# Node features in PSUM banks of their own, one piece ahead of the mask turns, in the first attention layer's lead-in

## The chip, the cores and the metric

The kernel runs on one core of one Trainium2 chip. The metric is the device time of one execution in microseconds (us). TensorE (PE) does matrix products and transposes, VectorE (DVE) and ScalarE (ACT) elementwise work, GpSimd (POOL) gathers, and SyncE (SP) issues most of the DMAs. PE writes its results to PSUM, eight banks of 512 fp32 values a partition here called bank 0 to bank 7. ACT and DVE read them from there.

## What is computed

A graph of N = 3125 nodes with 64 features and E = 53125 edges passes through four residual blocks, each followed by a layer norm. The last block is three graph attention layers in a row:

```python
x = _layernorm(x + _L0_gnn_ref(x, edge_index, edge_attr_8, ...))   # edge MLP, summed by destination
x = _layernorm(x + _L1_gnn_ref(edge_index, edge_type_9, x, ...))   # relations, mean by destination
x = _layernorm(x + _L2_gnn_ref(x, L2_gnn_weight, src, dst, edge_type_16))
x = _layernorm(x + _L3_gnn_ref(x, edge_index, ...))                # three of these, relu between:
def _gat_conv(x, src, dst, W, a_src, a_dst, b, n_nodes):
    h = x @ W
    e = (h @ a_src)[src] + (h @ a_dst)[dst]
    e = jnp.where(e > 0, e, NEG_SLOPE * e)
    m = jax.ops.segment_max(e, dst, num_segments=n_nodes)
    ex = jnp.exp(e - m[dst])
    s = jax.ops.segment_sum(ex, dst, num_segments=n_nodes)
    out = jax.ops.segment_sum((ex / (s[dst] + 1e-16))[:, None] * h[src], dst, num_segments=n_nodes)
    return out + b
```

## The kernel before

Nodes lie in 25 blocks of 128 (BLOCKS), five blocks to a chunk (CHUNK). The attention layers are computed densely: a 3200 by 3200 matrix of pair counts is cut into 25 pieces of 5 by 5 blocks (PIECE = 3200 columns on 128 partitions). Layer n = 0 also makes an additive mask from the counts, 0 where a pair has an edge and -1e30 where not, transposed, since the maximum over sources needs destinations on the partitions.

Each engine has its own program, written out in order, and the engines meet at semaphores. The lead-in of layer 0 is the five pieces before the layer's main loop starts. For each piece c (or m) it takes these steps:

- PE `turn_X` transposes five blocks of X into bank 4 (spilling into bank 5), L2086. ACT `copy_XT_chunk` copies them to SBUF, L953.
- PE `make_h` multiplies them by the weights into bank 6, L2096. ACT `copy_h_chunk` copies the result, L959. DVE `columns` takes the attention columns from it, L1598 to L1602.
- DVE `find_present` waits for the piece's counts from DRAM (`raw_in` on SP, L587). On a piece of the diagonal it adds the identity, L1565. It then writes 1 where a count is positive, L1567.
- PE `turn_mask` transposes the 25 blocks of that into banks 4 to 7, L2069. ACT and DVE `scale_mask` each scale a part of it into SBUF, L946 and L1574. SP `mask_out` stores it to DRAM, L602.
- PE `turn_as` turns the source column of five blocks into rows in bank 4, L2104. ACT `copy_as_row` copies them, L965.
- DVE `largest_in_piece` adds those rows to the piece's mask and takes the maximum, five operations and five accumulator reads, L1587.

All PE steps share banks 4 to 7. So each of them calls `banks_free()`, which waits until every earlier result in these banks has been read: the copies of X, h and the rows, and both halves of the scaling. PE's order for a piece is `turn_X`, `make_h`, `turn_mask`, `turn_as`, and ACT's order is the same. DVE's order is `find_present(m)`, `columns(m)`, `largest_in_piece(m - 1)`, `scale_mask(m)`, and a last `largest_in_piece(4)` after the loop. SP issues `raw_in(0)` and then for each piece `raw_in(m + 1)`, `diagonal_out(m)` on diagonal pieces, and `mask_out(m)`. It waits at each for what the transfer needs, so `raw_in(m + 2)` stands behind `mask_out(m)`.

Just ahead of the lead-in DVE runs the third layer norm: the variance (L1441), a wait for ACT's square root (L798), a reciprocal (L1443), and seven products that write X (L1446), for which `turn_X` waits. Behind the lead-in DVE computes `dst_columns(0, 0)` (L1650 to L1655) from the maxima, and the main loop begins, in which DVE shifts (L1665), weighs (L1680) and goes on with the other mask pieces, and PE sums (L2145). Banks 0 to 3 are used by the stage before the layer norm and by `sum_group` in the main loop. In the lead-in they lie idle.

Of the kernel before, what the change touches and what calls it, by code (L numbers as in the profile page):

```python
# [27 lines left out]
N, F, E, NREL, NTYPE = 3125, 64, 53125, 9, 16  # L28
P = 128
# [32 lines left out]
def gnn_kernel(nc, x, ints, prev_dst, attr_t, w0_pq, w0_attr, w0_out, w1, b1, w2, w3, w3_t, a3, b3, out):  # L62
# [17 lines left out]
    with ctx:  # L80
# [242 lines left out]
        def pieces_by(m):  # L323

            return m + (CHUNK - 1) * (m // BLOCKS)

        def last_of_layer(m):

# [457 lines left out]
        def _(act):  # L786
# [163 lines left out]
            def copy_XT_chunk(n, c):  # L950

                act.wait_ge(S("xT_psum"), 3 * len(XG) + n * CHUNK + c + 1)
                A.activation(xt_area[0:F, c % 2 * CHUNK * P:(c % 2 + 1) * CHUNK * P],  # L953
                             bank(4, 0, CHUNK * P, F), ACT.Relu if n else ACT.Copy).then_inc(S("xT"), 1)

            def copy_h_chunk(n, c):

                act.wait_ge(S("gh_psum"), n * CHUNK + c + 1)
                A.activation(blocks_of(node_hs[n % 2], c, F + 2), bank(6, 0, CHUNK * (F + 2)), ACT.Copy)\  # L959
                    .then_inc(S("gh"), 1)  # L960

            def copy_as_row(n, c):

                act.wait_ge(S("gas_psum"), n * CHUNK + c + 1)
                A.activation(blocks_of(as_rows[n % 2], c, P), bank(4, 0, CHUNK * P), ACT.Copy)\  # L965
                    .then_inc(S("gas_row"), 1)

            def copy_dst_rows(n, c):
# [6 lines left out]
            def copy_out_T(n, c):  # L975
# [4 lines left out]
                             bank(c % 2 * 2, 0, 1024, F + 1).rearrange("p (a w) -> p a w", a=2)[:, :, 0:320],  # L980
                             ACT.Copy).then_inc(S("gout_T"), 1)

            for n in range(3):
                for c in range(CHUNK) if n == 0 else (CHUNK - 1,):
                    copy_XT_chunk(n, c)
                    copy_h_chunk(n, c)
                    if n == 0:
                        scale_mask(c)
                    copy_as_row(n, c)
                copy_dst_rows(n, 0)  # L990
                for c in range(CHUNK):
                    for q in range(CHUNK):
                        m = (n * CHUNK + c) * CHUNK + q
                        for b in range(q * CHUNK, (q + 1) * CHUNK):
                            t = (n * CHUNK + c) * BLOCKS + b
                            act.wait_ge(S("gshifted"), t + 1)
                            A.activation(w_slot(t), w_slot(t), ACT.Relu, bias=node_col(n, 3)[:, b:b + 1])\  # L997
                                .then_inc(S("gclamped"), 1)
                            if last_of_layer(m):
                                act.wait_ge(S("gclamped"), t + 1)  # L1000
                                A.activation(w_slot(t), w_slot(t), ACT.Exp, scale=-1.0).then_inc(S("gexp"), 1)
                        if n == 0 and c < CHUNK - 1:
                            scale_mask(m + CHUNK)
                        if not last_of_layer(m):
                            act.wait_ge(S("gclamped"), CHUNK * (m + 1))
                            A.activation(w_group(m), w_group(m), ACT.Exp, scale=-1.0).then_inc(S("gexp"), 1)  # L1006
                        if c < CHUNK - 1 and q == 4:
                            copy_dst_rows(n, c + 1)
                        if c and q == 1:
                            copy_out_T(n, c - 1)  # L1010
                        if c and n < 2:
                            if q == 2:
                                copy_XT_chunk(n + 1, c - 1)
                                copy_h_chunk(n + 1, c - 1)
                            if q == 3:
                                copy_as_row(n + 1, c - 1)
                copy_out_T(n, CHUNK - 1)
# [4 lines left out]
        def _(dve):  # L1022
# [408 lines left out]
            link(V.tensor_scalar(col(10), col(10), 1.0, None, ALU.max))  # L1431
            V.reciprocal(col(11), col(10))
            link(V.tensor_copy(col(12), av[:, :, F]))
            def layer_norm(n):

                link(V.tensor_reduce(col(0), xv(nA[:, :]), axis=AX.X, op=ALU.add))
                link(V.tensor_scalar(col(0), col(0), 1.0 / F, None, ALU.mult))
                link(V.tensor_tensor(xv(nA[:, :]), xv(nA[:, :]),
                                     col(0).unsqueeze(2).to_broadcast([P, BLOCKS, F]), ALU.subtract))
                link(V.tensor_tensor(nB[:, :], nA[:, :], nA[:, :], ALU.mult))  # L1440
                V.tensor_reduce(col(1), xv(nB[:, :]), axis=AX.X, op=ALU.add).then_inc(S("ln_var"), 1)  # L1441
                dve.wait_ge(S("ln_std"), n + 1)
                link(V.reciprocal(col(3), col(2)))  # L1443
                for q, nb in enumerate(XG):
                    b = slice(4 * q, 4 * q + nb)
                    V.tensor_tensor(xv(X[:, :])[:, b, :], xv(nA[:, :])[:, b, :],  # L1446
                                    col(3)[:, b].unsqueeze(2).to_broadcast([P, nb, F]), ALU.mult)\
                        .then_inc(S("ln_done"), 1)
                dve.wait_ge(S("ln_done"), (n + 1) * len(XG))
# [109 lines left out]
            def find_present(m):  # L1559

                c, q = m // CHUNK, m % CHUNK
                dve.wait_ge(S(f"raw_in{m % 2}"), 16 * (m // 2 + 1))
                if c == q:
                    d = raw(m).rearrange("p (a w) -> p a w", w=P)[:, ::CHUNK + 1, :]
                    link(V.tensor_tensor(d, d, ident[:, :].unsqueeze(1).to_broadcast([P, CHUNK, P]), ALU.add))  # L1565
                reached(dve, S("mask_psum"), m)
                V.tensor_scalar(present, raw(m), 0.0, None, ALU.is_gt).then_inc(S("present"), 1)  # L1567

            def scale_mask(m):

# [128 lines left out]
            dve.wait_ge(S("w_in"), 16 * 20)  # L1699
            for n in range(3):  # L1700
                if n == 0:
                    for m in range(CHUNK):
                        find_present(m)
                        columns(n, m)
                        if m:
                            largest_in_piece(m - 1)
                        scale_mask(m)
                    largest_in_piece(CHUNK - 1)
                else:
                    largest_head(n, 0)  # L1710
# [43 lines left out]
        def _(pe):  # L1754
# [307 lines left out]
            def turn_mask(m):  # L2062

                pe.wait_ge(S("present"), m + 1)
                banks_free()
                for d in range(CHUNK):
                    for b in range(CHUNK):
                        at = (b * CHUNK + d) * P
# [7 lines left out]
            def turn_X(n, c):  # L2076

                if n:
                    pe.wait_ge(S("gat_done"), (n - 1) * CHUNK + c + 1)
                else:  # L2080
                    pe.wait_ge(S("ln_done"), 3 * len(XG))
                banks_free()
                source = nA if n else X
                for b in range(CHUNK):
                    at = (c * CHUNK + b) * F
                    i = T.transpose(bank(4, b * P, (b + 1) * P, F), source[:, at:at + F], ident[:, :])  # L2086
                i.then_inc(S("xT_psum"), 1)
                rows_done["xT"] += 1

            def make_h(n, c):  # L2090

                pe.wait_ge(S("xT"), 3 * len(XG) + n * CHUNK + c + 1)
                banks_free()
                for b in range(CHUNK):
                    at = (c % 2 * CHUNK + b) * P
                    i = T.matmul(bank(6, b * (F + 2), (b + 1) * (F + 2)), xt_area[0:F, at:at + P],  # L2096
                                 w3_sb[:, n * (F + 2):(n + 1) * (F + 2)], start=True, stop=True)
                i.then_inc(S("gh_psum"), 1)
                rows_done["gh"] += 1
# [8 lines left out]
            def turn_as(n, c):  # L2108

                pe.wait_ge(S("gcols"), n * CHUNK + c + 1)  # L2110
                banks_free()
                rows_from(4, blocks_of(node_col(n, 0), c)).then_inc(S("gas_psum"), 1)
                rows_done["gas_row"] += 1

            def turn_dst(n, c):
# [18 lines left out]
            def sum_group(n, c, q):  # L2134
# [6 lines left out]
                for b in range(q * CHUNK, (q + 1) * CHUNK):  # L2141
# [6 lines left out]
                                     start=b == 0, stop=b == BLOCKS - 1)  # L2148
                    i.then_inc(S("gsummed"), 1)

            for n in range(3):
                for c in range(CHUNK) if n == 0 else (CHUNK - 1,):
                    turn_X(n, c)
                    make_h(n, c)
                    if n == 0:
                        turn_mask(c)
                    turn_as(n, c)
# [68 lines left out]
```

## Time and profile before

| | us |
|---|---|
| median of 3 runs | 2557.02 |
| lowest, highest | 2549.42, 2557.90 |
| the profiled execution | 2556.55 |
| its span, first to last instruction | 2554.7 |
| lead-in, from the first transpose of X (1529.07) to the last maximum (1595.74) | 66.7 |

| engine | busy us | share of the span |
|---|---|---|
| DVE | 2181.8 | 85% |
| PE | 1586.9 | 62% |
| ACT | 1046.7 | 41% |
| POOL | 930.7 | 36% |

The shares are averages over stages that differ much. What the lead-in costs has to be read from its own stretch. In rows of the timeline, the first number is the start in us from the span's start and the second the length of the merged instructions; the brackets at the end give the engine's idle time just before and what ended it.

### The profile page before, as it was taken

How to read it: one execution, taken by the hardware profiler on the slowest of the kernel's cores; microseconds unless marked ns; L12 is line 12 of the kernel's file. 1: busy time of each engine (PE TensorE's matmuls, PEld its weight loads, DVE VectorE, ACT ScalarE, POOL GpSimd, SP SyncE). 2: the span in 40 equal slices, each digit the busy share in tenths (PEclk: the TensorE clock that was granted, in tenths of full speed). 3: DMA queues.
4: the chain of work that ended last, by engine and by line, in shares of the span. 5: the costliest groups of instructions: out<-in, count | busy, mean ns of one | idle time of the engine just before them, and what ended most of it. 6: DMA issues, size and time to landing. Idle time of an engine off the chain costs nothing. (4 is left out here: it accounts for less than half of the span.)

```text
span 2554.7 us, 41535 instructions
## 1 busy us (share of the span) xinstructions
PE 1586.9 (62%) x10225; PEld 1022.3 (40%) x10280; DVE 2181.8 (85%) x5618; ACT 1046.7 (41%) x1562; POOL 930.7 (36%) x952
## 2 busy tenths in 40 slices
PE   2048788776896945555555545566665777746675
PEld 2036666655552333333333334343342333323332
DVE  4879888776788499898999984998988999989997
ACT  2013333222201233333333322766664666746664
POOL 3767777777221077777777700000000000000000
PEclk8558778555655856565556665787877788868878
DMA  5312222221000422223222324555453444444431
GB/s 144 91 28 49 46 47 47 44 43 35 1 0 19 187 78 78 78 77 103 77 78 77 102 86 141 187 189 182 159 186 120 154 142 141 129 141 154 141 103 51
DMA packets 126755, 251.31 MB, mean 98 GB/s; under 512 B 66066, under 2 KB 83411, under 8 KB 123739
## 3 DMA queue, kind: packets, MB, share of 16 engines
q1 hardware_dynamic: 98395, 220.10, 25.8%
q0 software_dynamic: 28160, 28.89, 5.8%
q8 instruction: 83, 1.36, 0.2%
q14 instruction: 117, 0.96, 0.1%
HBM read 165.87 MB, written 83.01 MB: 97 GB/s over the span
## 5 line engine op out<-in xcount | busy, mean ns | idle before, releaser
L1517 DVE TENSOR_SCALAR arena<-iota_bf,arena 128x128 bf16<-128x128 bf16 x2200 | 384.1, 291 | 32.2 <-PE PS L2039 30.5
L2145 PE MATMUL PS<-arena,node_h 128*65 128x320 f32 x1000 | 336.3, 500 | 90.7 <-DVE arena L1680 90.6
L997 ACT ACTIVATE arena<-arena,node_cols 128x640 f32<-128x640 f32 x375 | 300.2, 827 | 199.2 <-DVE arena L1665 199.2
L737 POOL DMA_INDIRECT late<-rel_rows,idx_ring x260 | 261.7, 1006 | 175.6 <-DMA rel_rows<-arena 96.6
L1665 DVE SCALAR_TENSOR_TENSOR arena<-arena,node_cols 128x640 f32<-128x640 f32 x375 | 304.7, 880 | 7.6 <-ACT arena L971 3.9
L737 POOL DMA_INDIRECT late<-src_rows,idx_ring x260 | 257.8, 991 | 90.5 <-issue 78.4
L2035 PE MATMUL PS<-zero_pairs,ident_bf 128*128 128x384 bf16 (+1 forms) x276 | 114.9, 535 | 234.8 <-issue 142.1
L2145 PEld LDWEIGHTS PS<-arena,node_h 128*65 128x65 f32 x1000 | 156.5, 161 | 258.4 <-DVE arena L1680 102.6
L1680 DVE TENSOR_TENSOR arena<-arena 128x3200 f32<-128x3200 f32 x72 | 251.1, 3487 | 0.2 <-issue 0.2
L2145 PE MATMUL PS<-arena,late 128*65 128x320 f32 x500 | 177.3, 522 | 65.8 <-DVE arena L1680 65.7
L1006 ACT ACTIVATE arena<-arena 128x3200 f32<-128x3200 f32 x72 | 206.5, 2868 | 1.7
L873 ACT ACTIVATE late<-PS 128x512 bf16<-128x512 bf16 x110 | 65.7, 597 | 316.2 <-PE PS L1883 316.2
L1870 PE MATMUL PS<-zero_bf,late 128*128 128x296 bf16 (+1 forms) x220 | 81.3, 370 | 165.4 <-DVE late L1387 104.5
L1874 PE MATMUL PS<-xt_area,late 128*128 128x74 bf16 (+1 forms) x2640 | 173.6, 230 | 0.0
L1913 PE MATMUL PS<-arena,late 128*128 x1320 | 171.0, 219 | 0.8
L1874 PEld LDWEIGHTS PS<-xt_area,late 128*128 128x128 bf16 x2640 | 156.4, 122 | 14.3 <-issue 0.2
L932 ACT ACTIVATE arena<-PS 128x1280 f32 x110 | 134.9, 1226 | 51.2 <-PE PS L2039 50.3
L2145 PEld LDWEIGHTS PS<-arena,late 128*65 128x65 f32 x500 | 80.6, 166 | 156.4 <-DVE arena L1680 73.0
L1636 DVE CUSTOM_DVE_ANT_0 late<-arena 128x3200 bf16<-128x3200 bf16 x40 | 139.5, 3488 | 0.0
L1913 PEld LDWEIGHTS PS<-arena,late 128*128 128x128 bf16 x1320 | 125.7, 104 | 31.5 <-issue 2.8
L2039 PEld LDWEIGHTS PS<-arena 128*128 128x128 bf16 x1100 | 115.7, 137 | 45.2 <-issue 39.4
L2035 PEld LDWEIGHTS PS<-zero_pairs,ident_bf 128*128 128x128 bf16 x330 | 30.2, 115 | 257.3 <-issue 237.2
(307 smaller groups left out, 3257.1 us busy)
## 6 DMA issues: line engine op xcount, KB each, us to landing
arena<-pair_counts SPq DMA_DIRECT2D x75, 800.0 KB, 4.4
arena<-edge_mask SPq DMA_DIRECT2D x50, 800.0 KB, 4.2
pair_counts<-arena SPq DMA_DIRECT2D x22, 1600.0 KB
late<-pair_counts SPq DMA_DIRECT2D x25, 800.0 KB, 7.9
edge_mask<-arena SPq DMA_DIRECT2D x25, 800.0 KB, 6.4
rel_rows<-arena SPq DMA_DIRECT2D x25, 512.0 KB, 2.6
arena<-attr_parts SPq DMA_DIRECT2D x440, 18.0 KB
attr_parts<-arena SPq DMA_DIRECT2D x6, 1248.0 KB, 7.7
```

What stands on the lines that cost most here:

```text
L737: pool.indirect_dma_start(row_slot(k)[:, s * F:(s + 1) * F], None, table, bass.IndirectOffsetOnAxis(ap=idx_ring[:, c:c + 1], axis=0))\
L932: A.activation(window(super_parity(k, 2))[:, ds(at * P + P, CSTEP * P)], pair_sums(k - 2, 1, CSTEP + 1), ACT.Copy).then_inc(S("pairs_copie ...
L997: A.activation(w_slot(t), w_slot(t), ACT.Relu, bias=node_col(n, 3)[:, b:b + 1])\
L1006: A.activation(w_group(m), w_group(m), ACT.Exp, scale=-1.0).then_inc(S("gexp"), 1)
L1517: i = V.tensor_scalar(pair_hot(k, a)[:, s * P:(s + 1) * P], iota_bf[:, 0:P], index[:, ds(g * CSTEP + s, 1)], None, ALU.is_equal)
L1636: V.tensor_tensor_reduce(out=masked, in0=slab(mask_slabs, m, NP_), in1=as_rows[n % 2], op0=ALU.add, op1=ALU.max, scale=1.0, scalar=-3e38, ...
L1665: V.scalar_tensor_tensor(out=w_slot(t), in0=rows[:, CHUNK * P:], scalar=node_col(n, 2)[:, b:b + 1], in1=rows[:, 0:CHUNK * P], op0=ALU.min, ...
L1680: V.tensor_tensor(w_group(m), w_group(m), slab(count_slabs, m, PIECE), ALU.mult)\
L1874: i = T.matmul(PS[:, ds(slots[s] * w + b * 512, n_cols)], hot_ring[:, h:h + P], part(kk, a, n_cols)[:, s, :], start=False, stop=s == GS - ...
L1913: i = T.matmul(ps, hot_T[:, (kk % 2 * GS + s) * P:(kk % 2 * GS + s + 1) * P], q_parts[:, ds(bs[s] * (3 * F) + a * F, F)], start=False, sto ...
L2035: T.matmul(pair_sums(kk, a, min(a + 4, CSTEP + 1)), ident_bf[:, :], zero_pairs[:, 0:(min(a + 4, CSTEP + 1) - a) * P], start=True, stop=Fal ...
L2145: i = T.matmul(bank(c % 2 * 2 + half, 0, 320, F + 1), node_hs[n % 2][:, b * (F + 2):b * (F + 2) + F + 1], w_group(m)[:, (b % CHUNK * 2 + h ...
```

## The change

In layer 0's lead-in alone, X and the rows of the source column use bank 0 (spilling into bank 1) and h uses bank 2, by `feature_bank`. The general `banks_free()` gives way there to waits on just what the new banks need. On PE and ACT the features of piece c + 1 are placed between the mask turn of piece c and the rows of piece c. On DVE `find_present(0)` moves into the third layer norm, ahead of the wait for the square root, and `largest_in_piece(m)` moves behind `find_present(m + 1)` and `columns(m + 1)`. Layers 1 and 2 and the main loop keep their order and banks.

```diff
+        def feature_bank(n, k):
+            return k if n else k - 4
...
# ACT
+            copy_XT_chunk(0, 0)
+            copy_h_chunk(0, 0)
+            for c in range(CHUNK):
+                scale_mask(c)
+                if c < CHUNK - 1:
+                    copy_XT_chunk(0, c + 1)
+                    copy_h_chunk(0, c + 1)
+                copy_as_row(0, c)
             for n in range(3):
-                for c in range(CHUNK) if n == 0 else (CHUNK - 1,):
-                    copy_XT_chunk(n, c)
-                    copy_h_chunk(n, c)
-                    if n == 0:
-                        scale_mask(c)
-                    copy_as_row(n, c)
+                if n:
+                    copy_XT_chunk(n, CHUNK - 1)
+                    copy_h_chunk(n, CHUNK - 1)
+                    copy_as_row(n, CHUNK - 1)
...
# DVE, in layer_norm
                 V.tensor_reduce(col(1), xv(nB[:, :]), axis=AX.X, op=ALU.add).then_inc(S("ln_var"), 1)
+                if n == 2:
+                    find_present(0)
                 dve.wait_ge(S("ln_std"), n + 1)
...
# DVE, lead-in
                 if n == 0:
+                    columns(0, 0)
                     for m in range(CHUNK):
-                        find_present(m)
-                        columns(n, m)
-                        if m:
-                            largest_in_piece(m - 1)
                         scale_mask(m)
-                    largest_in_piece(CHUNK - 1)
+                        if m + 1 < CHUNK:
+                            find_present(m + 1)
+                            columns(n, m + 1)
+                        largest_in_piece(m)
...
# PE
             def turn_mask(m):
                 pe.wait_ge(S("present"), m + 1)
-                banks_free()
+                if m < CHUNK:
+                    reached(pe, S("mask_scaled_a"), m)
+                    reached(pe, S("mask_scaled_v"), m)
+                else:
+                    banks_free()
...
             def turn_X(n, c):
-                banks_free()
+                if n:
+                    banks_free()
+                else:
+                    reached(pe, S("gas_row"), c - 1)
...
             def make_h(n, c):
                 pe.wait_ge(S("xT"), 3 * len(XG) + n * CHUNK + c + 1)
-                banks_free()
+                if n:
+                    banks_free()
+                else:
+                    reached(pe, S("gh"), c)
...
             def turn_as(n, c):
                 pe.wait_ge(S("gcols"), n * CHUNK + c + 1)
-                banks_free()
-                rows_from(4, blocks_of(node_col(n, 0), c)).then_inc(S("gas_psum"), 1)
+                if n:
+                    banks_free()
+                else:
+                    pe.wait_ge(S("xT"), 3 * len(XG) + min(c + 2, CHUNK))
+                    reached(pe, S("gas_row"), c)
+                rows_from(feature_bank(n, 4), blocks_of(node_col(n, 0), c)).then_inc(S("gas_psum"), 1)
...
+            turn_X(0, 0)
+            make_h(0, 0)
+            for c in range(CHUNK):
+                turn_mask(c)
+                if c < CHUNK - 1:
+                    turn_X(0, c + 1)
+                    make_h(0, c + 1)
+                turn_as(0, c)
```

## Rows read from the trace of the kernel before

**Rows 1.** The chain that ended last, its shares of the span by line.

```profile
by line: DVE arena L1665 5.9%; DVE late L1636 3.7%; issue 3.2%; DVE arena L1680 3.2%; ACT arena L997 2.8%; ACT arena L1006 2.0%; PE PS L2145 1.6%; DVE late L1625 0.9%; DVE nA L1694 0.5%; DVE late L1612 0.3%; PE PS L2104 0.3%; PE PS L2096 0.
```

**Rows 2.** Busy time by stretch: us, PE, PEld, DVE, ACT, POOL, granted clock, DMA, GB/s.

```profile
1529.00:1541.40 12.40, 7.74 (x45) 6.43 (x45) 3.77 (x9) 3.81 (x4) 0.00 (x0) 0.50 0.28 106
1541.40:1554.20 12.80, 7.74 (x45) 6.44 (x45) 5.84 (x17) 3.81 (x4) 0.00 (x0) 0.50 0.39 130
...
1600.50:2554.00 953.50, 612.58 (x2415) 327.49 (x2415) 884.95 (x1056) 598.70 (x544) 0.00 (x0) 0.79 0.44 144
```

**Rows 3.** Waits from 1500 to 1610: who <- whom, us in total, times, longest.

```profile
DVE node_cols L1598 <- ACT node_h L959: 30.0, 5, 7.8
...
PE PS L2104 <- DVE arena L1574: 9.3, 4, 2.4
```

**Rows 4.** Timeline, end of the layer norm and first piece.

```profile
1526.23 0.31 DVE L1443 RECIPROCAL c<-c 128x25 f32<-128x25 f32 x1 [0.38 <-ACT c L798]
...
1528.85 0.82 DVE L1565 TENSOR_TENSOR late<-late,ident 128x640 uint16<-128x640 uint16 x1
...
1529.07 1.25 PE L2086 MATMUL PS<-ident,X 128*64 128x128 f32 x5 [16.03 <-DVE X L1446]
1529.71 0.99 DVE L1567 TENSOR_SCALAR arena<-late 128x3200 bf16<-128x3200 uint16 x1
1530.35 0.70 ACT L953 ACTIVATE xt_area<-PS 64x640 f32<-64x640 f32 x1 [4.15 <-PE PS L2086]
```

**Rows 5.** Timeline, second piece and the start of the third's maxima.

```profile
1541.52 1.25 PE L2086 MATMUL PS<-ident,X 128*64 128x128 f32 x5 [0.94 <-issue]
1542.80 0.70 ACT L953 ACTIVATE xt_area<-PS 64x640 f32<-64x640 f32 x1 [1.49 <-PE PS L2086]
...
1543.60 2.37 PE L2096 MATMUL PS<-w_sb,xt_area 64*128 64x66 f32 x10 [0.83 <-ACT xt_area L953]
1546.00 0.45 ACT L959 ACTIVATE node_h<-PS 128x330 f32<-128x330 f32 x1 [2.50 <-PE PS L2096]
...
1546.97 2.83 PE L2069 MATMUL PS<-ident_bf,arena 128*128 128x128 bf16 x25 [1.00 <-ACT node_h L959]
1547.31 0.83 DVE L1587 CUSTOM_DVE_ANT_0 late<-arena 128x640 bf16<-128x640 bf16 x1 [0.31 <-DVE node_h L1602]
...
1549.83 1.97 ACT L946 ACTIVATE arena<-PS,small 128x2048 bf16<-128x2048 bf16 x1 [3.38 <-PE PS L2069]
...
1551.05 0.76 DVE L1574 TENSOR_SCALAR arena<-PS 128x1152 bf16<-128x1152 bf16 x1
...
1552.05 1.30 PE L2104 MATMUL PS<-ident,node_cols 128*128 128x128 f32 x5 [2.25 <-DVE arena L1574]
...
1553.38 0.70 ACT L965 ACTIVATE arena<-PS 128x640 f32<-128x640 f32 x1 [1.58 <-PE PS L2104]
...
1560.14 0.83 DVE L1587 CUSTOM_DVE_ANT_0 late<-arena 128x640 bf16<-128x640 bf16 x1 [0.37 <-DVE node_h L1602]
```

**Rows 6.** Timeline, the last piece's maxima, first and last of ten instructions.

```profile
1591.93 0.83 DVE L1587 CUSTOM_DVE_ANT_0 late<-arena 128x640 bf16<-128x640 bf16 x1 [2.42 <-ACT arena L965]
...
1595.66 0.08 DVE L1587 DVE_READ_ACCUMULATOR2_ANT seg_max<- 128x1 f32 x1
```

**Rows 7.** Timeline of PE, and the chain's row of a short make_h.

```profile
1577.49 0.73 PE L2104 MATMUL PS<-ident,node_cols 128*128 128x128 f32 x5 [2.36 <-DVE arena L1574]
...
1620.22 7.17 PE L2145 MATMUL PS<-arena,node_h 128*65 128x320 f32 x20 [4.53 <-DVE arena L1680]
...
1627.23 1.56 PE L2069 MATMUL PS<-ident_bf,arena 128*128 128x128 bf16 x25
...
2213.14 1.66 PE PS L2096 x10
```

**Rows 8.** SP's issues of raw_in, and the times to landing of all 25 of them.

```profile
1516.43 0.83 SPq L587 DMA_DIRECT2D late<-pair_counts  x2
...
1539.04 0.39 SPq L602 DMA_DIRECT2D edge_mask<-arena  x1
1539.53 0.47 SPq L587 DMA_DIRECT2D late<-pair_counts  x1
...
DMA to landing us min/median/max: 4.7/7.9/8.7
```

More of the change, by code:

```diff
@@ L953, in copy_XT_chunk @@
                 A.activation(xt_area[0:F, c % 2 * CHUNK * P:(c % 2 + 1) * CHUNK * P],
-                             bank(4, 0, CHUNK * P, F), ACT.Relu if n else ACT.Copy).then_inc(S("xT"), 1)
+                             bank(feature_bank(n, 4), 0, CHUNK * P, F), ACT.Relu if n else ACT.Copy)\
+                    .then_inc(S("xT"), 1)
             def copy_h_chunk(n, c):
                 act.wait_ge(S("gh_psum"), n * CHUNK + c + 1)
-                A.activation(blocks_of(node_hs[n % 2], c, F + 2), bank(6, 0, CHUNK * (F + 2)), ACT.Copy)\
+                A.activation(blocks_of(node_hs[n % 2], c, F + 2), bank(feature_bank(n, 6), 0, CHUNK * (F + 2)),
+                             ACT.Copy)\
                     .then_inc(S("gh"), 1)
@@ L964, in copy_as_row @@
                 act.wait_ge(S("gas_psum"), n * CHUNK + c + 1)
-                A.activation(blocks_of(as_rows[n % 2], c, P), bank(4, 0, CHUNK * P), ACT.Copy)\
+                A.activation(blocks_of(as_rows[n % 2], c, P), bank(feature_bank(n, 4), 0, CHUNK * P), ACT.Copy)\
                     .then_inc(S("gas_row"), 1)
@@ L1433, in _, with find_present @@
             link(V.tensor_copy(col(12), av[:, :, F]))
+            def find_present(m):
+                c, q = m // CHUNK, m % CHUNK
+                dve.wait_ge(S(f"raw_in{m % 2}"), 16 * (m // 2 + 1))
+                if c == q:
+                    d = raw(m).rearrange("p (a w) -> p a w", w=P)[:, ::CHUNK + 1, :]
+                    link(V.tensor_tensor(d, d, ident[:, :].unsqueeze(1).to_broadcast([P, CHUNK, P]), ALU.add))
+                reached(dve, S("mask_psum"), m)
+                V.tensor_scalar(present, raw(m), 0.0, None, ALU.is_gt).then_inc(S("present"), 1)
             def layer_norm(n):
@@ L1556, in _ @@
             layer_norm(2)
[L1559 to L1567, printed above, removed]
             def scale_mask(m):
@@ L2085, in turn_X @@
                     at = (c * CHUNK + b) * F
-                    i = T.transpose(bank(4, b * P, (b + 1) * P, F), source[:, at:at + F], ident[:, :])
+                    i = T.transpose(bank(feature_bank(n, 4), b * P, (b + 1) * P, F), source[:, at:at + F],
+                                    ident[:, :])
                 i.then_inc(S("xT_psum"), 1)
@@ L2092, in make_h @@
                 pe.wait_ge(S("xT"), 3 * len(XG) + n * CHUNK + c + 1)
-                banks_free()
+                if n:
+                    banks_free()
+                else:
+                    reached(pe, S("gh"), c)
                 for b in range(CHUNK):
                     at = (c % 2 * CHUNK + b) * P
-                    i = T.matmul(bank(6, b * (F + 2), (b + 1) * (F + 2)), xt_area[0:F, at:at + P],
+                    i = T.matmul(bank(feature_bank(n, 6), b * (F + 2), (b + 1) * (F + 2)), xt_area[0:F, at:at + P],
                                  w3_sb[:, n * (F + 2):(n + 1) * (F + 2)], start=True, stop=True)
@@ L2149, in sum_group @@
                     i.then_inc(S("gsummed"), 1)
-            for n in range(3):
[L2152 to L2157, printed above, removed]
+            turn_X(0, 0)
[6 more added lines that the diff above has]
+                turn_as(0, c)
+            for n in range(3):
+                if n:
+                    turn_X(n, CHUNK - 1)
+                    make_h(n, CHUNK - 1)
+                    turn_as(n, CHUNK - 1)
                 turn_dst(n, 0)
```

## The prediction

> **What bounds the kernel now.** I read the chain of waits first. It starts only at 1874.68 us and doesn't reach the lead-in, so it tells what bounds the attention layers' main loop and nothing of the stretch that is changed. There DVE's lines L1665, L1636 and L1680 lead, and PE's sums L2145 hold 1.6% of the span [rows 1]. The table of stretches says the same: from 1600.5 to the end DVE is busy 885 of 953.5 us, 93% [rows 2]. DVE works in order, and its main loop starts only when the lead-in's last maximum is done, so a lead-in shorter by some amount should end the kernel earlier by about that amount.
>
> Inside the lead-in no engine is full. Per piece of about 12.8 us PE is busy 7.74, DVE 5.84, ACT 3.81 [rows 2]. That is a chain through all three, and the waits show its links: DVE waits 30.0 us in five times for ACT's copy of h, and PE's rows wait 9.3 us in four times for the scaled mask, because rows and mask share bank 4 [rows 3]. The timeline of one piece gives the chain in order: X, its copy, h, its copy, mask turn, scaling, rows, copy of the rows, next X [rows 5]. One piece's maxima start at 1547.31 and the next's at 1560.14: 12.83 us [rows 5].
>
> **The change part by part**, with the durations of the second piece [rows 5] at the clock of 0.50 [rows 2].
>
> 1. *Head.* `find_present(0)` moves ahead of the square root's wait. It takes from 1528.85 to 1529.71 + 0.99 = 1530.70, that is 1.85 us, and used to lie beside X and h on PE. Now X's products stand behind it on DVE, and PE's `turn_X` behind those. DVE idled 0.38 us there [rows 4], so X is ready 1.85 - 0.38 = 1.47 us later. Its counts: SP issues both first pieces by 1516.43 + 0.83 = 1517.26, and the slowest of 25 loads took 8.7 us, so they lie there at 1525.96 at worst [rows 8], while DVE would reach the wait at 1526.23 - 0.38 = 1525.85 [rows 4]. Cost bounded between 1.47 and 1.6; I take **+1.47**.
>
> 2. *First piece.* Count from the start T of the first `turn_X`. Copy of X at T + 1.28 [rows 4], h 0.80 after that (1542.80 to 1543.60), h ends 2.37 later at T + 4.45. Now the mask turn waits neither for h's copy nor for `present`: it follows on PE, ends at T + 7.28. ACT scales from T + 7.31 (0.03 later, as from 1549.80 to 1549.83) to T + 9.28, copies the next X until T + 9.98, whose turn (1.25) ran on PE under the scaling. Then h of piece 1 from T + 10.08 to 12.45, the rows of piece 0 to 13.75, their copy to 14.48, and the first maxima at about T + 14.5. Before it was 1547.31 - 1529.07 = 18.24 [rows 4, 5]. **-3.74.**
>
> 3. *Steady cycle.* The chain is now rows 1.30, mask 2.83 directly behind it, hand-over 0.03, ACT's scaling 1.97, copy of the next X 0.70, hand-over 0.10, h 2.37 = **9.30 us** in place of 12.83. Out of the chain fall the transpose of X 1.25 (under the scaling), h's copy 0.45, the rows' copy 0.70, and the waits between. Three such cycles lead to the fourth maxima. What covers what: DVE's 5.84 a piece fits in 9.30. The order of DVE makes the scaling of a piece wait behind the last piece's maxima (3.81: 1591.93 to 1595.74, rows 6), but PE needs that scaling only a mask turn later. On SP `raw_in(m + 2)` still stands behind `mask_out(m)`, which stands behind DVE's scaling. The issue follows the mask's by 0.49 and lands in 4.7 to 8.7 us [rows 8], and DVE wants the data one cycle after that scaling: 9.30 against at most 9.2. It just holds, and late data would delay a `present` that PE needs only some 4 us later.
>
> 4. *Last piece.* After the fourth rows PE has only a mask turn and rows: 2.83 + 0.03 + 1.97 + 0.70 = 5.53 to the end of the rows' copy, against 0.03 + 0.70 for the fourth maxima's start: 4.80 apart. From first to last maxima: 3 x 9.30 + 4.80 = 32.7, before 1591.93 - 1547.31 = 44.62 [rows 5, 6]. **-11.92.** DVE's own way, 3.81 + 0.76 = 4.57, is shorter.
>
> 5. *Back-to-back PE work.* No row shows rows of the source column directly followed by a mask turn with its waits already met. The nearest is L2145 followed by a mask turn, where no gap opens (1620.22 + 7.17 = 1627.39, next start 1627.23) [rows 7]. The other end is a mask turn whose wait has just been met: 0.52 us after the copy (1546.00 + 0.45 to 1546.97) [rows 5]. There are up to two such joints in each of five pieces. Between 0 and 5 us, a gain excluded since PE can't start before its data; I take 0, because here the waits are old.
>
> At the clock of now: 1.47 - 3.74 - 11.92 = **-14.2 us**.
>
> 6. *TensorE's clock.* Before, no stretch of PE without a pause in the lead-in is longer than the 2.83 of a mask turn [rows 5], and the granted clock is 0.50, the lower level of 1.2 GHz; after 1600.5 PE's busy share is about the same, 64% against 60%, in unbroken runs of 7 us and more, and the clock is 0.79 [rows 2, 7]. The run of 7.17 us at 1620.22 is followed by a mask turn of 1.56 us instead of 2.83: the clock had come up to 2.4 GHz in it [rows 7]. The new order makes one stretch of h, rows, mask and X: 2.37 + 1.30 + 2.83 + 1.25 = 7.75 us. So I expect it to come up within that stretch, for the mask sooner than for h and the rows, which stand first. Bounds from rows at either level: nothing, or for all of it five masks x 1.27, four rows x (1.30 - 0.73) and four h x (2.37 - 1.66) = 6.35 + 2.28 + 2.84 = 11.5 [rows 5, 7]. I take half of the masks' share, **-3.2**.
>
> The sum is -17.4 against the profiled execution's 2556.55, which is 0.5 below the median of 2557.02: **2539 us**.
>
> The page "TensorE: Matmul & The Clock Gate" of the Trainium skill, under "A second HAM failure mode: psum-queue depth-cycling", tells of a kernel whose small PE pauses between groups kept the clock going up and down rather than staying up. By that rule the term lies between my two bounds, and the trace agrees so far that the lead-in's one short visit to the upper level (rows of 0.73 at 1577.49, rows 7) was lost again.
>
> **The rivals.**
>
> A. *Forecast*: chain of 9.3 us, clock up in part of the masks: 2539, by the terms 2535 to 2542.
>
> B. *The clock stays at 1.2 GHz.* For it: a pause of 1.97 + 0.70 + 0.10 - 1.25 = 1.5 us a cycle remains, and 60% busy didn't raise it before. Against it: the unbroken 7.75. Time 2556.55 - 14.2 = 2542.3; with the joints of point 5, up to 2547.
>
> C. *The clock stays up.* All of point 6: 2556.55 - 14.2 - 11.5 = 2531. The loads then come close: a cycle of 9.30 - 1.27 - 0.57 - 0.71 = 6.75 is shorter than 0.49 + 7.9, the median landing [rows 8], so DVE would wait for counts and some of it is given back: 2531 to 2536.
>
> D. *The banks were not what held it.* If ACT, in order, took the place of the banks at every piece, the cycle would stay at about 12.8 and the head's 1.47 would be the only effect: 2558. For it: ACT's scaling and X's copy now stand in a row on the new chain. Against it: ACT has 3.81 us of work in a piece [rows 2], and each of its old idle stretches ended with a PE step that now comes earlier. The Trainium skill has a case for this rival: on the page named above, under "HAM oscillation", double-buffering PSUM gave a matmul kernel no further gain.
>
> E. *Slower: the clock in the main loop.* The loop starts some 14 us earlier in another rhythm with the clock. L2145 holds 1.6% of 2554.7 = 41 us of the chain [rows 1] at a mean clock of 0.79 [rows 2]. Down at 0.50 throughout these would take 41 x (0.79 / 0.50 - 1) = 24 us more: 2542.3 + 24 = 2566. It decides from a mean clock of 0.59, where 41 x (0.79 / 0.59 - 1) = 14 eats the gain. Against it: the loop's runs of PE are not touched.
>
> **How the numbers follow.** A 0.55, B 0.25, C 0.08, D 0.08, E 0.04. A measurement can tell about 0.3% from no change, 7.7 us, so faster means under 2549.4 and slower over 2564.7. A, B and C are faster, 0.88; I put 0.87, since the runs before lie 8.5 us apart. D is the same, and with that 0.01 makes 0.09; E is slower, 0.04. The range reaches from C's 2531 over A to B with the joints at 2547, and 3 us of the runs' own spread: 2531 to 2550.
>
> **What would show it.** Right: the first `turn_X` some 1.5 us later against the layer norm; maxima starting every 9.3 us or less; mask turn directly behind the rows, and X under the scaling; DVE's wait for h's copy a fraction of 30 us; some mask turns of 1.56. Wrong: a gap between rows and mask turn; DVE waiting before L1567 for counts; PE waiting for `present`; a cycle near 12.8. The forecast falls if the lead-in shrinks by 14 us or more and the end doesn't come earlier, which would mean that the main loop gives it back.

## The result and the profile after

The changed kernel took 2531.2 us in the median of 4 runs (2528.5 to 2537.6), the kernel before beside it 2556.9 (4 runs): ratio 0.9908, 95% interval 0.9889 to 0.9926. Measured once more among the experiments it took 2535.9 us in 6 runs against 2555.8 in 13, ratio 0.9926, 0.9909 to 0.9944. The forecast was 2539 us, range 2531 to 2550, so the first measurement lies at the very bottom of the range.

The profiled execution took 2537.6 us with a span of 2535.8, 18.9 less than before. To see where that comes from I cut the span in three: up to the third layer norm's variance reduction (L1441 before, L1463 after), from there to the first operation behind the lead-in's last maximum, which is where the last maximum is done, and the rest. All figures are in us.

| | before | after |
|---|---|---|
| start of the variance reduction | 1524.03 | 1525.67 |
| from there to the first transpose of X | 5.04 | 6.21 |
| to the first maxima | 23.28 | 19.39 |
| cycles from maxima to maxima | 12.83, 12.72, 12.16, 6.91 | 8.45, 7.33, 6.17, 4.62 |
| stretch, to behind the last maximum | 71.75 | 49.81 |
| rest | 958.92 | 960.32 |

The middle stretch is 21.94 us shorter. The stage ahead was 1.64 us later in this execution and the rest 1.40 longer. Neither is touched by the change; the experiments show below how far they move by themselves.

The stretches of the changed kernel, from one piece's maxima to the next, answer to [rows 2]. Columns are us, busy us of PE, PEld, DVE, ACT and POOL with instruction counts, the granted clock, the DMA share and GB/s:

```profile
1531.80:1545.00 13.20, 10.65 (x71) 9.40 (x72) 2.55 (x12) 4.84 (x6) 0.00 (x0) 0.63 0.25 73
1545.00:1553.50 8.50, 6.41 (x49) 5.95 (x48) 5.87 (x17) 3.70 (x4) 0.00 (x0) 0.70 0.60 198
1553.50:1560.80 7.30, 5.73 (x56) 5.08 (x55) 5.83 (x17) 3.70 (x4) 0.00 (x0) 0.77 0.51 185
1560.80:1567.00 6.20, 3.73 (x41) 3.15 (x39) 5.74 (x17) 3.70 (x4) 0.00 (x0) 1.00 0.64 211
1575.50:2535.00 959.50, 622.08 (x2425) 331.63 (x2425) 886.48 (x1062) 599.69 (x545) 0.00 (x0) 0.78 0.45 146
```

DVE and ACT do about the same work per piece as before, in less time. The mean clock of a stretch, 0.50 in nearly the whole lead-in before, climbs from 0.63 to 1.00. The last row is the main loop: 0.78 against 0.79.

The waits of the stretch, which answer to [rows 3]:

```profile
DVE node_cols L1612 <- ACT node_h L964: 10.1, 4, 5.2
PE PS L2121 <- ACT xt_area L957: 8.2, 5, 2.1
...
PE PS L2087 <- DVE arena L1454: 0.4, 1, 0.4
```

DVE waits 10.1 us for h's copy instead of 30.0, and 5.2 of that in the first piece. PE's rows no longer wait for the scaled mask. What PE still waits for, some 1.6 us a piece, is the copy of X (L957), which stands on ACT behind the scaling.

The timeline of the head, and then one cycle, which answer to [rows 4] and [rows 5]:

```profile
1527.41 0.81 DVE L1452 TENSOR_TENSOR late<-late,ident 128x640 uint16<-128x640 uint16 x1
...
1528.25 0.99 DVE L1454 TENSOR_SCALAR arena<-late 128x3200 bf16<-128x3200 uint16 x1
1529.16 0.31 DVE L1467 RECIPROCAL c<-c 128x25 f32<-128x25 f32 x1
...
1531.88 1.25 PE L2107 MATMUL PS<-ident,X 128*64 128x128 f32 x5 [17.00 <-DVE X L1470]
...
1541.73 1.33 PE L2121 MATMUL PS<-w_sb,xt_area 64*128 64x66 f32 x10 [1.68 <-ACT xt_area L957]
...
1542.98 1.14 PE L2129 MATMUL PS<-ident,node_cols 128*128 128x128 f32 x5
...
1543.91 2.86 PE L2087 MATMUL PS<-ident_bf,arena 128*128 128x128 bf16 x25
...
1544.16 0.70 ACT L971 ACTIVATE arena<-PS 128x640 f32<-128x640 f32 x1 [0.62 <-PE PS L2129]
1545.06 0.82 DVE L1601 CUSTOM_DVE_ANT_0 late<-arena 128x640 bf16<-128x640 bf16 x1 [0.97 <-ACT arena L971]
...
1546.58 0.74 PE L2107 MATMUL PS<-ident,X 128*64 128x128 f32 x5
...
1546.81 1.97 ACT L950 ACTIVATE arena<-PS,small 128x2048 bf16<-128x2048 bf16 x1 [1.95 <-PE PS L2087]
...
1548.68 0.68 ACT L957 ACTIVATE xt_area<-PS 64x640 f32<-64x640 f32 x1
...
1549.42 1.85 PE L2121 MATMUL PS<-w_sb,xt_area 64*128 64x66 f32 x10 [2.10 <-ACT xt_area L957]
```

This is the forecast chain: in this cycle h, rows and mask turn follow each other on PE without a gap, the transpose of X lies under ACT's scaling, then ACT copies X at once and PE makes the next h. New against the forecast is the 1.33 of h, which took 2.37 before [rows 5].

### The profile page after: what moved, and what is told of

Same layout as the page of the kernel before. It is cut to its first block and busy times, and to the rows that moved or that the text cites. A ratio compares the mean times of both kernels' runs of the same rounds, so it can differ in the third digit from the quotient of the medians.

```text
span 2535.8 us, 41553 instructions
## 1 busy us (share of the span) xinstructions
PE 1609.7 (63%) x10279; PEld 1021.0 (40%) x10280; DVE 2181.3 (86%) x5618; ACT 1045.7 (41%) x1562; POOL 930.8 (37%) x952
## 5 line engine op out<-in xcount | busy, mean ns | idle before, releaser
L2174 PE MATMUL PS<-arena,node_h 128*65 128x320 f32 x1000 | 342.7, 508 | 85.8 <-DVE arena L1694 85.8
L2049 PE MATMUL PS<-zero_pairs,ident_bf 128*128 128x512 bf16 x330 | 135.9, 544 | 216.4 <-issue 130.6
```

The costliest lines, as they stand in the source:

```text
L2049: T.matmul(pair_sums(kk, a, min(a + 4, CSTEP + 1)), ident_bf[:, :], zero_pairs[:, 0:(min(a + 4, CSTEP + 1) - a) * P], start=True, stop=Fal ...
L2174: i = T.matmul(bank(c % 2 * 2 + half, 0, 320, F + 1), node_hs[n % 2][:, b * (F + 2):b * (F + 2) + F + 1], w_group(m)[:, (b % CHUNK * 2 + h ...
```

## The experiments

All figures below, in us, are of the same cut: the stretch from the variance reduction to behind the last maximum, and the rest. X is the time from the variance reduction to the first transpose of X, first maxima the time to these, and start is when the reduction starts. Each line is one profiled execution; the two of the changed kernel differ by 1.04 in the stretch.

| run | X | first maxima | cycles | stretch | rest | start |
|---|---|---|---|---|---|---|
| before | 5.04 | 23.28 | 12.83, 12.72, 12.16, 6.91 | 71.75 | 958.9 | 1524.0 |
| after | 6.21 | 19.39 | 8.45, 7.33, 6.17, 4.62 | 49.81 | 960.3 | 1525.7 |
| the same again | 6.22 | 19.53 | 8.46, 7.33, 7.06, 4.62 | 50.85 | 961.9 | 1525.5 |
| order alone | 6.33 | 23.38 | 12.68, 12.63, 12.11, 7.41 | 72.05 | 958.7 | 1514.1 |
| banks alone | 4.93 | 20.65 | 9.49, 9.42, 8.97, 4.62 | 57.00 | 961.0 | 1523.2 |
| mask test back | 4.93 | 19.37 | 8.06, 8.40, 7.47, 4.62 | 51.77 | 958.9 | 1525.2 |
| work ahead of X | 6.14 | 17.52 | 8.45, 7.89, 8.41, 4.62 | 50.74 | 959.9 | 1515.4 |
| h split off | 6.22 | 20.20 | 9.09, 8.51, 9.03, 4.61 | 55.30 | 958.6 | 1524.8 |
| pause filled | 6.21 | 19.30 | 8.30, 6.72, 7.52, 4.95 | 50.64 | 959.6 | 1518.1 |
| X two ahead | 6.32 | 18.77 | 7.36, 6.27, 6.59, 4.86 | 47.70 | 959.3 | 1518.2 |
| and loads first | 6.32 | 18.58 | 6.18, 7.45, 6.17, 4.68 | 46.91 | 959.7 | 1518.9 |
| all steps | 4.90 | 20.95 | 6.04, 6.04, 5.15, 3.97 | 46.00 | 961.1 | 1516.0 |

**Order without banks.** `feature_bank` gives the shared banks back, and all four PE steps of the lead-in call the general wait:

```diff
-            return k if n else k - 4
+            return k
...
-                if n:
-                    banks_free()
-                else:
-                    reached(pe, S("gas_row"), c - 1)
+                banks_free()
```

> The new order on PE, ACT and DVE, but all results in the shared banks 4 to 7 with the general wait for every earlier reader. I follow the stretch from the start of the third layer norm's variance reduction to the end of the lead-in's last maximum: 71.7 us before the change, 49.8 with it. Theory (the banks of their own make the room): X of the next piece has to wait for DVE's half of the scaling, which stands behind the last piece's maxima; cycle = rows 1.30 + copy 0.73 + maxima 3.81 + scaling 0.76 + X 1.28 + copy 0.80 + h 2.40 + copy 0.52 = 11.6 us against 12.8 before; stretch about 68, time about 2553. Rival (running a piece ahead does it, the banks hardly matter): stretch near 50, time near 2531.

Measured: 2555.7 us, ratio 0.9999, 0.9984 to 1.0014; stretch 72.05, as before the change. Running ahead alone is worth next to nothing: from the first X on it takes 65.72 instead of 66.71, and the moved mask test takes that 1 us back in the head, 6.33 instead of 5.04. The cycle is even longer than forecast, 12.6 instead of 11.6: between rows and X it goes through the rows' copy, the mask turn and ACT's scaling, 0.95 + 2.83 + 2.26, and not through DVE's maxima. The timeline of PE and ACT in one cycle:

```profile
1537.52 2.83 PE L2083 MATMUL PS<-ident_bf,arena 128*128 128x128 bf16 x25 [0.95 <-issue]
1540.38 1.97 ACT L950 ACTIVATE arena<-PS,small 128x2048 bf16<-128x2048 bf16 x1 [3.07 <-PE PS L2083]
1542.60 1.25 PE L2100 MATMUL PS<-ident,X 128*64 128x128 f32 x5 [2.26 <-ACT arena L950]
...
1544.69 2.37 PE L2111 MATMUL PS<-w_sb,xt_area 64*128 64x66 f32 x10 [0.83 <-ACT xt_area L957]
...
1547.90 1.30 PE L2119 MATMUL PS<-ident,node_cols 128*128 128x128 f32 x5 [0.84 <-ACT node_h L964]
1549.24 0.70 ACT L971 ACTIVATE arena<-PS 128x640 f32<-128x640 f32 x1 [1.70 <-PE PS L2119]
```

Ahead of every PE step stands a wait: 2.26, 0.83 and 0.84 us for ACT, and 0.95 for which the profile names nobody, where the code waits for ACT's copy of the rows. PE's work is 2.83 + 1.25 + 2.37 + 1.30 = 7.75, with the waits 12.63.

**Banks without the order.** The banks stay, PE, ACT and DVE go back to the old order:

```diff
             for c in range(CHUNK):
+                turn_X(0, c)
+                make_h(0, c)
                 turn_mask(c)
-                if c < CHUNK - 1:
-                    turn_X(0, c + 1)
-                    make_h(0, c + 1)
                 turn_as(0, c)
```

> Banks of their own for X, h and rows, but the old order on PE, ACT and DVE, and the first mask test back behind the layer norm. Theory: mask turn and rows follow h without a pause, the next X waits for the rows' copy, which stands on ACT behind the scaling; cycle = h 2.37 + mask 2.83 + 0.03 + scaling 1.97 + rows' copy 0.70 + 0.17 + X 1.28 + copy 0.80 = 10.15 us at the lower clock, about 1 less where the clock comes up; stretch 57 to 61, time about 2541 to 2546: about half of the gain. Rival (only the order matters): stretch about 70, time about 2556.

Measured: 2543.0 us, ratio 0.9957, 0.9941 to 0.9972; stretch 57.00. So the banks by themselves give 14.75 of the 21.94 us, and only on top of them do the order and the mask test's move bring the other 7.2. Not all of that is the order's: the mean clock from the first X on was 0.60 here against 0.73 and 0.69 in the change's two profiles, and h took 2.39 to 2.40 in the first four pieces. Put back to the lower level by the durations of PE's steps, this stretch would be about 59 us and the change's about 56, an estimate that leaves the order some 3 us. PE and ACT in one cycle:

```profile
1547.15 0.69 ACT L971 ACTIVATE arena<-PS 128x640 f32<-128x640 f32 x1
1547.99 0.81 PE L2102 MATMUL PS<-ident,X 128*64 128x128 f32 x5 [2.19 <-ACT arena L971]
...
1549.59 2.40 PE L2116 MATMUL PS<-w_sb,xt_area 64*128 64x66 f32 x10 [0.79 <-ACT xt_area L957]
1551.92 2.85 PE L2082 MATMUL PS<-ident_bf,arena 128*128 128x128 bf16 x25
...
1554.56 1.07 PE L2124 MATMUL PS<-ident,node_cols 128*128 128x128 f32 x5
```

h, mask turn and rows are joined, but X waits for the rows' copy and stands in the chain with nothing to cover it.

**The first mask test back behind the layer norm.**

```diff
-                if n == 2:
-                    find_present(0)
...
+                    find_present(0)
                     columns(0, 0)
```

> The changed kernel with the first mask test alone moved back behind the layer norm. Theory: it costs the head 1.2 to 1.5 us where the change put it, and behind the layer norm it lies beside X and h on PE, done 1.85 us after X against the 4.4 us until the first mask turn: stretch 48.3 to 48.6, time about 1.3 us less, 2530. Rival (it paid by the mask turn being ready sooner): stretch 50 or longer.

Measured: 2534.6 us (4 runs), not to be told from the change; stretch 51.77, longer by 1 to 2 us where 1.3 less was forecast. X did start 1.28 us earlier, as worked out, but the first maxima came at the same time:

```profile
1530.15 1.25 PE L2106 MATMUL PS<-ident,X 128*64 128x128 f32 x5 [15.71 <-DVE X L1468]
...
1540.01 2.40 PE L2120 MATMUL PS<-w_sb,xt_area 64*128 64x66 f32 x10 [1.57 <-ACT xt_area L957]
```

The second h ran at the lower clock, 2.40 instead of 1.33, and that ate 1.07 of the 1.28. The head's price is right, but in this profile it wasn't collected.

**Work for PE ahead of the first X.** Idle transposes of a constant into an unused bank:

```diff
+            pe.wait_ge(S("ln_var"), 3)
+            for i in range(36):
+                T.transpose(bank(3).bitcast(bf16)[:, 0:P], ident_bf[:, :], ident_bf[:, :])
             turn_X(0, 0)
```

> The changed kernel with 36 idle transposes of a constant into an unused bank, between the end of the variance reduction and the first X, so that PE is at work before the lead-in. Theory (the clock comes up after unbroken work of PE, and it shortens the chain): the first X, h and mask turn run at 2.4 GHz, 0.5 + 1.06 + 1.29 = 2.9 us less up to the first maxima, and where the clock then stays up the cycles fall from 8.45 and 7.33 to 6.2 to 7; stretch 44 to 47, time about 2526 to 2529. Rival (the clock doesn't follow what PE did just before, or PE isn't on the chain): stretch 49.8 as it is, time 2531.

Measured: 2536.9 us (4 runs); stretch 50.74, outside the forecast 44 to 47. The first half of the theory held, the second fell. PE's timeline:

```profile
1517.37 4.00 PE L2182 MATMUL PS<-ident_bf 128*128 128x128 bf16 x36 [12.75 <-DVE c L1463]
1521.54 1.27 PE L2107 MATMUL PS<-ident,X 128*64 128x128 f32 x5 [0.17 <-DVE X L1470]
1523.60 1.33 PE L2121 MATMUL PS<-w_sb,xt_area 64*128 64x66 f32 x10 [0.79 <-ACT xt_area L957]
1524.86 1.57 PE L2087 MATMUL PS<-ident_bf,arena 128*128 128x128 bf16 x25
```

After 4.00 us of unbroken work h took 1.33 and the mask turn 1.57, and the first maxima came 1.87 earlier. But the clock didn't stay: the cycles were 8.45, 7.89 and 8.41, and the gain was gone by the fourth.

**Cutting the unbroken stretch.** One wait more in `turn_as`:

```diff
+                    pe.wait_ge(S("gh"), min(c + 2, CHUNK))
                     pe.wait_ge(S("xT"), 3 * len(XG) + min(c + 2, CHUNK))
```

> The changed kernel with one wait more: PE's rows wait until ACT has copied the next piece's h, so that the unbroken stretch h, rows, mask turn, X is cut in two after h. At the same clock that adds the copy 0.45 and a hand-over 0.1 to each of four cycles, 2.2 us. Theory (the unbroken stretch brings the clock up): the clock stays lower, cycles go to 9 to 9.9 instead of 8.45, 7.33 and 6.17, stretch from the variance reduction to the last maximum 55 to 59 us. Rival (the clock comes up with PE's busy share, whatever the pauses): 51 to 53.

Measured: 2542.1 us, ratio 0.9960, 0.9937 to 0.9983; stretch 55.30, at the short end of the theory's 55 to 59. The clock over this lead-in and PE's rows of one piece:

```profile
1531.00:1580.00 49.00, 32.34 (x225) 29.14 (x225) 28.30 (x84) 18.49 (x20) 0.00 (x0) 0.67 0.47 152
```

```profile
1551.79 1.30 PE L2129 MATMUL PS<-ident,node_cols 128*128 128x128 f32 x5 [0.58 <-issue]
```

The wait itself is 4 x 0.58 = 2.3 us of the 4.5 against the repeat of the change. The clock fell only from 0.69 or 0.73 to 0.67. This supports the theory in size, not in mechanism: the clock came up without the long stretch too, and h took 1.33 in two of the four following pieces.

**Filling the pause.** Twelve idle transposes between X and h of each following piece:

```diff
                     turn_X(0, c + 1)
+                    for i in range(12):
+                        T.transpose(bank(3).bitcast(bf16)[:, 0:P], ident_bf[:, :], ident_bf[:, :])
                     make_h(0, c + 1)
```

> The changed kernel with 12 idle transposes of a constant into an unused bank between X and h of each following piece, in the pause in which PE waits for ACT; they take 0.7 to 1.3 us, less than the pause of 1.5 to 2.1. Theory (pauses let the clock fall): with PE always at work the clock stays at 2.4 GHz after the first piece and the cycles come to 6.2 to 6.8, which DVE's 5.84 us of work then bounds; stretch 46 to 48. Rival (the clock has its own rhythm): 49 to 52, cycles of 7 to 8.5 as in the earlier profiles.

Measured: stretch 50.64, time 2534.6 (2 runs), as the rival had it. The clock over the lead-in:

```profile
1524.30:1568.70 44.40, 32.13 (x273) 29.17 (x273) 28.35 (x84) 18.51 (x20) 0.00 (x0) 0.73 0.53 171
```

0.73, just as in the change's first profile; its repeat has 0.69. The pauses in front of h were shortened to between 0.96 and 1.43 us, not closed, so this isn't yet PE without a pause. The clock didn't answer to what was filled. What exactly lifts and drops it is left open by these runs.

**X two pieces ahead.** The rows move to banks 2 and 3, h further along in bank 3, and PE and ACT handle X behind h:

```diff
             make_h(0, 0)
+            turn_X(0, 1)
             for c in range(CHUNK):
                 turn_mask(c)
                 if c < CHUNK - 1:
-                    turn_X(0, c + 1)
                     make_h(0, c + 1)
+                if c < CHUNK - 2:
+                    turn_X(0, c + 2)
                 turn_as(0, c)
```

> A further step: X runs two pieces ahead (PE order mask, h of the next piece, X of the one after it, rows; ACT copies X behind h), with the rows in banks 2 and 3 and h further along in bank 3. The copy of X falls out of the chain, and PE waits for nobody between mask turns. Theory: the pause of 1.5 to 2.1 us a cycle is gone, DVE bounds the cycle at about 6.2 to 6.5 us; stretch 44 to 47, 3 to 5 us less than with the change. Rival (PE at 1.2 GHz bounds it, 7.75 us a cycle): stretch 50.

Measured: 2534.3 us, ratio 0.9927, 0.9909 to 0.9945; stretch 47.70, 2 to 3 us less than with the change, a little short of the forecast. PE's wait for X's copy is gone but for the first piece, and the next ones stand in the list of waits:

```profile
PE PS L2094 <- DVE arena L1461: 5.1, 3, 3.0
```

```profile
DVE arena L1461 <- DMA late<-pair_counts: 1.4, 2, 1.1
```

The mask test on DVE (L1461) now comes too late for PE, and twice it waited itself for a load of counts, which stands on SP behind the store of a mask.

**Loads ahead of stores.** On top of the last kernel, only SP's order:

```diff
             raw_in(0)
+            raw_in(1)
+            diagonal_out(0)
             for m in range(CHUNK):
-                raw_in(m + 1)
-                diagonal_out(m)
+                if m + 2 <= CHUNK:
+                    raw_in(m + 2)
                 mask_out(m)
```

> X two pieces ahead, and besides only the order on SP: the next load of counts is issued ahead of the store of a mask, for which it has no need to wait. Theory: DVE's two waits for a load, 1.4 us, vanish, the cycle of 7.36 falls to about 6.3, stretch 46 to 47 against 47.7. Rival (the load waits for the transfer and not for its place in the queue): DVE still waits about 1.4 us.

Measured: stretch 46.91, 2532.0 us (3 runs); DVE's wait for loads is gone from the list. So it was the place in the queue that made the loads late, not the transfer. The cycle that the wait had lengthened fell from 7.36 to 6.18; another rose to 7.45. PE's wait for the mask test halved:

```profile
PE PS L2096 <- DVE arena L1463: 2.4, 2, 1.8
```

**All steps together**: besides these two, the first mask test back, 28 idle transposes ahead of X, and on DVE

```diff
                         if m + 1 < CHUNK:
                             find_present(m + 1)
+                        if m:
+                            largest_in_piece(m - 1)
+                        if m + 1 < CHUNK:
                             columns(n, m + 1)
-                        largest_in_piece(m)
+                    largest_in_piece(CHUNK - 1)
```

> X two pieces ahead with banks as in the run before, and four steps more: the first mask test back behind the layer norm (its 1.28 us in the head), 28 idle transposes on PE during the layer norm's last products (the first piece at 2.4 GHz, 1.9 us), each next mask test ahead of the last piece's maxima on DVE (PE waited 5.1 us in three times for it), and the loads of counts issued ahead of the stores of masks (DVE waited 1.4 us for a load). Theory (what is left is DVE's own work, 5.84 us a piece): first maxima at 16 to 16.5 us, cycles 5.9 to 6.4, stretch 41 to 44, time 2526 to 2529, 28 us less than before the change. Rival (two pieces ahead was already at the bound): stretch 47.

Measured: 2526.7 us (6 runs), ratio 0.9902, 0.9877 to 0.9927, the lowest median of all; its interval overlaps that of the change. The stretch is 46.00, not 41 to 44. (Maxima come a step later here, so the column "first maxima" can't be compared.) The cycles of 6.04 are as forecast, and DVE bounds them:

```profile
1541.42 0.76 DVE L1595 TENSOR_SCALAR arena<-PS 128x1152 bf16<-128x1152 bf16 x1 [0.23 <-DVE node_h L1623]
1542.09 0.98 DVE L1463 TENSOR_SCALAR arena<-late 128x3200 bf16<-128x3200 uint16 x1
...
1547.46 0.76 DVE L1595 TENSOR_SCALAR arena<-PS 128x1152 bf16<-128x1152 bf16 x1 [0.23 <-DVE node_h L1623]
```

From one scaling to the next 6.04 us with 0.23 idle. What missed is the start: the clock stayed down at first, and the first two h took 2.40.

```profile
1517.96 3.15 PE L2195 MATMUL PS<-ident_bf 128*128 128x128 bf16 x28 [12.75 <-DVE c L1472]
...
1529.16 2.40 PE L2133 MATMUL PS<-w_sb,xt_area 64*128 64x66 f32 x10
...
1533.62 1.71 PE L2098 MATMUL PS<-ident_bf,arena 128*128 128x128 bf16 x25
```

From 1517.96 to 1533.50 PE was busy 14.75 of 15.54 us at a granted clock of 0.50. From 1533.62 to 1553.00 it was busy only 13.20 of 19.38 us, at 0.99. So here neither unbroken work nor PE's busy share accounts for the clock.

**The change again.**

> The changed kernel as it is, once more, beside the kernel before. In the profiles so far the layer norm's variance reduction starts between 1514 and 1526 us, the stretch from there depends on the kernel, and from the last maximum to the end it is 958.7 to 961 us whatever the kernel. Theory (only the stretch is worth anything, the rest of the differences between runs comes from the stages ahead): the median over many runs lies 21.9 us below that of before within 3 us, and stretch and rest are as in the first profile within 2 us. Rival (the main loop gains too, 25.7 as in the first measurement): the rest is shorter than 958.9 by some 4 us.

Measured: 2535.9 us, stretch 50.85, rest 961.9. The median lies 19.8 us below that of before, within the 3 us of 21.9. In all twelve profiles the rest is between 958.6 and 961.9 us, while the stage ahead ends anywhere between 1514.1 and 1525.7, in kernels that don't differ there. So the main loop gains nothing, and the 25.7 us of the first four runs held some luck of the stages ahead. That this is also what spreads the unprofiled runs is inferred: only one run of each kernel has a profile.

## Why the prediction held, and where it missed

- *What bounds it.* Right: with a lead-in shorter by 21.94 us the profiled execution ended 18.9 earlier, after a start 1.64 later and with a rest 1.4 longer. The lead-in was a chain held together by the shared banks: with the order alone it hardly moves, with the banks alone it gives 14.75.
- *Point 1, the head.* Right in kind, a little too dear: forecast +1.47 as the least, measured 6.21 - 5.04 = 1.17, and 1.28 against the kernel with the mask test back. The counts lay there in time.
- *Point 2, the first piece.* Forecast 18.24 to 14.5, measured 18.24 to 19.39 - 6.21 = 13.18. The order of events is the forecast one; of the 1.3 us more, 1.07 are the clock in the second h and 0.19 in the rows.
- *Points 3 and 4, the cycles.* For three cycles the chain is the forecast one, link by link: 8.45, 7.33 and 6.17. With h, rows and mask turn put back to 2.40, 1.33 and 2.87, their lengths at the lower clock in this work, they come to an estimated 9.0 to 9.1, and in the repeat to 9.0, so 9.30 was some 0.3 too long. The steps that it adds up overlap where they follow each other at once: the mask turn starts 1.12 after rows of 1.33. In the third DVE was nearly full too, with 0.37 us idle ahead of the maxima. The last cycle is not that chain: it is 4.62 in both profiles, DVE's maxima and scaling, which point 4 had at 4.57 and held to be shorter than PE's way. From first to last maxima it is 26.57 instead of 32.7.
- *Point 5.* No gap opens between rows and mask turn in three of four pieces. Ahead of the last mask turn PE waited 0.38 us for DVE's mask test. The gain that the point excluded is there, as the overlap just named.
- *Point 6, the clock, is the step that failed*: the term was mis-sized, and it was put in the wrong place. I took -3.2, half of what the masks could give, since h and the rows "stand first" in the unbroken stretch. In the profile h ran faster in every following piece, 1.33, 1.85, 1.33 and 1.33 instead of 2.37, and the masks of the next two pieces still took 2.86 and 2.87. PE's timeline further on:

```profile
1551.20 1.33 PE L2129 MATMUL PS<-ident,node_cols 128*128 128x128 f32 x5
1552.32 2.87 PE L2087 MATMUL PS<-ident_bf,arena 128*128 128x128 bf16 x25
...
1557.83 1.33 PE L2121 MATMUL PS<-w_sb,xt_area 64*128 64x66 f32 x10 [1.57 <-ACT xt_area L957]
...
1559.69 1.56 PE L2087 MATMUL PS<-ident_bf,arena 128*128 128x128 bf16 x25
...
1566.28 1.57 PE L2087 MATMUL PS<-ident_bf,arena 128*128 128x128 bf16 x25 [0.38 <-DVE arena L1454]
```

The clock came up late in one stretch, outlasted the pause, and the next h had it. Against the lengths at the lower clock just named, h gave 3.76, the rows 1.33 and the fourth mask turn 1.31, together 6.4 us, where I had bounds of 0 and 11.5; the last mask turn lay beside DVE's 4.62 and gave nothing. In the repeat it was 5.2, and no mask turn there took less than 2.58. The reason that I gave, the unbroken stretch, wasn't confirmed: cutting it lowered the clock to 0.67 only, shortening the pauses didn't raise it, and with all steps 15 us of nearly unbroken work stayed at 0.50.
- *The sum.* It forecast 17.4 and the stretch gave 21.94. Of the 4.5 us between them 3.2 are the clock, 1.0 the cycles and 0.3 the head. The 25.7 us of the first four runs is more than the stretch gave: 2556.9 less 21.9 is 2535, close to the 2535.9 of the repeat, so I call the rest luck.
- *Rivals.* D, the banks aren't what held it, fell with the order alone: taking the banks away takes the whole gain. The Trainium skill's case under "HAM oscillation" on the page "TensorE: Matmul & The Clock Gate", where double-buffering PSUM gave nothing further, doesn't carry over to this stretch, where PE waited for readers of its own banks: the measurement decides. E, the main loop slower, fell with the rest of 958.6 to 961.9 us and its clock of 0.78 against 0.79. B and C are the two ends between which the clock lies: it neither stayed down nor stayed up.

The loads that point 3 said would "just hold" at 9.30 us held in the change, down to a cycle of 6.17. With X two pieces ahead DVE waited for them twice, 1.4 us in all, as rival C had it for short cycles.

## What to carry to other kernels

Where engines hand work round through shared buffers, look at what each step waits for before it may write: here a wait for every reader of four banks made one chain of three half-idle engines, and idle banks next to it were worth 15 us, the reordering alone next to nothing and on top of them 7, more than half of it through the clock by my estimate. Price a stretch by its chain at each level of TensorE's clock, give both ends, and don't expect to collect a saving of one microsecond that only changes where the clock's steps fall. When runs of one kernel differ by 10 us, cut the profile into stretches: the changed stretch told 1 us, the whole time didn't.

## What the runs showed of the hardware

- The granted clock followed neither PE's unbroken work nor its busy share in a way that these runs show. With 36 transposes, 4.00 us, ahead of X it was up for the first h and mask turn (1.33 and 1.57 us), and within the next two pieces it was lost again (a third h of 2.40). In the run with all steps it stayed at 0.50 through 15.54 us in which PE was busy 14.75, and then held 0.99 through 19.38 us in which PE was busy 13.20. Each is one profile. Over the lead-in, from the first X on, it was 0.53 before, 0.73 and 0.69 with the change, and 0.73 with twelve more transposes in each pause.
- h takes 1.33 us at the upper level, not the 1.66 that I took from [rows 7], against 2.40 at the lower: a factor of 1.8, like the mask turn's 2.85 to 1.56. Its ten weight loads shorten with it, from 2.20 to 1.19, and it gains as much from the clock as the transposes do.
